# ScalarE's and VectorE's order in the first mixture, the wait of its row loads, and the place of the second norm's pieces

### What is the reference?

```python
disp = jnp.zeros((E, CAP, Cx), x.dtype).at[ids_f, pos_c].add(xr * keep[:, None])
h = jax.nn.relu(jnp.einsum('enc,ech->enh', disp, ew1) + eb1[:, None, :])
eo = jnp.einsum('enh,ehc->enc', h, ew2) + eb2[:, None, :]
y = eo[ids_f, pos_c] * (probs_f * keep)[:, None]
```

```python
hmid = jax.nn.gelu(x @ w1e + b1e, approximate=False)
return (acc + (hmid @ w2e + b2e) * ce[:, None], None)
```

### Which lines change?

In the first mixture ScalarE's `xd_high` of an expert moves from behind the previous hidden layer's four ReLUs into the middle of a later one, and VectorE's `xd_low` goes behind the first eviction of output rows, the low parts of the third and fourth hidden tiles one eviction later. One pair of weight splits moves by an expert. GpSimd ends the stage without a drain, and SyncE waits for the scatters and the last low weights rather than for the end of the stage. In the second mixture the MLP's products and the second norm's pieces come one expert sooner; the transposes that read the norm stay where they are.

```diff
--- before.py
+++ after.py
@@ -447,7 +447,7 @@
                 sp.dma_start(xd[:, bts(k, 2 * NT), :], dv[:, bts(k, 2 * NT), :]).then_inc(s_disp[k], 16)
 
             sp.wait_ge(s_eo, 16 * E0 * NT)
-            sp.wait_ge(stage_done, ended(6))
+            sp.wait_ge(S("e0_low"), at(7))
             yv = y_rows.rearrange("(k n p) c -> k p n c", k=TOP0, p=128)
             for b in range(B):
                 if b >= 2:
@@ -589,7 +589,7 @@
                                             out_offset=bass.IndirectOffsetOnAxis(
                                                 ap=xd[:, ex * NT + t, ID:ID + 1].bitcast(i32), axis=0),
                                             bounds_check=YROWS - 1, oob_is_err=False).then_inc(s_eo, 16)
-            stage_end(pool, 6)
+            pool.sem_inc(stage_done, 1)
 
 
             def write_c(n):
@@ -808,17 +808,18 @@
                     if h < 2:
                         act.wait_ge(S("m0_hid"), at(n))
                         A_(hid_hl[e % 2][:, 0, h, :], hid_full[n % 4], ACT.Copy).then_inc(S("m0_high"), 1)
+                    if h == 1 and 1 <= e < E0 - 1:
+                        xd_high(e + 1)
 
             xd_high(0)
             xd_high(1)
-            for e in range(E0):
+            hidden0(0)
+            for e in range(1, E0):
                 hidden0(e)
-                if e < E0 - 2:
-                    xd_high(e + 2)
-                if e == 0:
+                if e == 1:
                     act.wait_ge(s_scattered[2], 16 * TOP0 * NT)
                     weights0_high(6)
-                if e == 1:
+                if e == 2:
                     weights0_high(7)
             stage_end(act, 6)
             A_(nm7[:, 0:1], epsc[:, 0:1], ACT.Sqrt)
@@ -1284,18 +1285,18 @@
                 if e < E0 - 1:
                     hidden0_low(e + 1, 0)
                     hidden0_low(e + 1, 1)
+                outputs0(e * NT)
                 if e < E0 - 2:
                     xd_low(e + 2)
-                outputs0(e * NT)
+                outputs0(e * NT + 1)
                 if e < E0 - 1:
                     hidden0_low(e + 1, 2)
-                outputs0(e * NT + 1)
+                outputs0(e * NT + 2)
                 if e < E0 - 1:
                     hidden0_low(e + 1, 3)
-                outputs0(e * NT + 2)
                 outputs0(e * NT + 3)
-                if e in (1, 2):
-                    weights0_low(5 + e)
+                if e in (0, 1):
+                    weights0_low(6 + e)
             stage_end(dve, 6)
 
 
@@ -1536,17 +1537,17 @@
                     accumulate(b, e)
                     if b == 0 and e < B - 2:
                         stats_z(e + 2)
-                    if b == 0 and e == 10:
+                    if b == 0 and e == 9:
                         dve.wait_ge(S("z_stats"), at(B - 1))
                         inverse_deviation(mv_z[:, 2 * NT:, 1], r_z[:, 2 * NT:], rz_P[:, 2 * NT:])
-                    if batch_beyond and e == (10 if b else 11):
+                    if batch_beyond and e == (9 if b else 10):
                         normalise11(b + 2)
                     if next_batch:
+                        if e == 6:
+                            add_mlp(b + 1)
                         if e == 7:
-                            add_mlp(b + 1)
+                            inverse_deviation(mv_x[:, :, 1], r_x, rx_P)
                         if e == 8:
-                            inverse_deviation(mv_x[:, :, 1], r_x, rx_P)
-                        if e == 9:
                             normalise12(b + 1)
                         if e == 11:
                             split_x(b + 1)
@@ -1965,9 +1966,9 @@
                             transpose11(b + 1)
                         if e == 2:
                             hidden11(b + 1, 0)
-                        if e == 4:
+                        if e == 3:
                             hidden11(b + 1, 1)
-                        if e == 6:
+                        if e == 5:
                             outputs11(b + 1)
                         if e == 10:
                             transpose12(b + 1)
```

### What did one profiled run look like?

The page is one execution under the profiler, slowest core; times in us unless marked ns, Lnnn a source line. Parts: engine busy times, 40 slices in busy tenths (PEclk is TensorE's granted clock), DMA queues, the critical chain, the costliest instruction groups (busy, mean ns, idle before and its releaser), DMA issues.

```text
span 1050.9 us, 17774 instructions
## 1 busy us (share of the span) xinstructions
PE 837.2 (80%) x5926; PEld 497.6 (47%) x5926; DVE 665.0 (63%) x1980; ACT 620.3 (59%) x927; POOL 601.7 (57%) x382
## 2 busy tenths in 40 slices
PE   1987557559997366707778868999999999999998
PEld 1334112125442244503223335777777777777776
DVE  4419999955655454539478757675757565656564
ACT  1644233313443344408964635988888888888996
POOL 4004999610667423410067784858686867677776
PEclk9989798987999588868989978999999999999999
DMA  4699100016100300032500000000000000000000
GB/s 126 104 118 217 56 0 0 15 34 191 32 12 6 84 8 21 6 116 60 160 0 1 1 0 1 2 12 0 10 0 10 0 10 0 11 0 10 0 11 12
DMA packets 50133, 38.31 MB, mean 36 GB/s; under 512 B 5483, under 2 KB 42078, under 8 KB 50078
## 3 DMA queue, kind: packets, MB, share of 16 engines
q1 hardware_dynamic: 47006, 35.17, 15.0%
q0 software_dynamic: 3072, 2.51, 0.8%
HBM read 18.05 MB, written 14.88 MB: 31 GB/s over the span
## 4 chain that ended last, share of the span: by engine, by line
PE 50%; DVE 11%; issue 5%; ACT 5%; POOL 4%; POOLq 2%; DMA 1%; SPq 1%; DVEq 0%; ACTq 0%
PE PS L1577 47%; DVE resid L1530 2%; PE PS L1584 2%; POOLq L178 2%; POOL disp L571 2%; POOL scratch L599 1%; ACT scratch L838 1%; DVE scratch L1429 1%; DVE scratch L1367 1%; ACT scratch L806 1%; POOL scratch L604 1%; DVE stats L1406 1%; SPq L436 1%; DMA A<-A 1%; DVE resid L1444 0%
## 5 line engine op out<-in xcount | busy, mean ns | idle before, releaser
L646 POOL TENSOR_TENSOR scratch<-scratch 128x1024 f16<-128x1024 f32 x128 | 273.0, 2135 | 112.5 <-ACT scratch L1003 109.6
L1577 PE MATMUL PS<-A,scratch 128*128 128x128 f16 x3456 | 223.3, 222 | 24.2 <-DVE A L1276 24.0
L1577 PEld LDWEIGHTS PS<-A,scratch 128*128 128x128 f16 x3456 | 209.4, 99 | 56.7 <-DVE A L1276 25.8
L1530 DVE SCALAR_TENSOR_TENSOR resid<-PS,coef,resid 128x128 f32<-128x128 f32 x512 | 144.1, 344 | 143.1 <-PE PS L1577 141.1
L1577 PE MATMUL PS<-A 128*128 (+1 forms) x768 | 188.6, 383 | 0.0
L999 ACT ACTIVATE scratch<-PS,cols 128x512 f32<-128x512 f32 x256 | 163.6, 684 | 8.2 <-PE PS L1577 6.3
L1577 PE MATMUL PS<-scratch,ident 128*128 128x512 f32 x176 | 98.7, 685 | 64.9 <-DVE scratch L1130 53.8
L1003 ACT ACTIVATE scratch<-scratch 128x1024 f16<-128x1024 f32 x128 | 135.3, 1057 | 5.2
L534 POOL TENSOR_TENSOR scratch<-A 128x1024 f32<-128x1024 f32 x32 | 76.6, 2405 | 89.4 <-DVE A L1106 76.2
L1577 PEld LDWEIGHTS PS<-A 128*128 128x128 f16 x768 | 72.5, 100 | 72.3 <-issue 10.9
L571 POOL DMA_INDIRECT disp<-A,scratch x64 | 65.0, 1016 | 47.6 <-DVE scratch L1218 29.9
(11 more groups left out here) (279 smaller groups left out, 1305.3 us busy)
## 6 DMA issues: line engine op xcount, KB each, us to landing
A<-A SPq DMA_DIRECT2D x22, 256.0 KB, 5.6
y_rows<-zeros SPq DMA_DIRECT2D x8, 512.0 KB, 6.2
A<-y_rows SPq DMA_DIRECT2D x16, 256.0 KB, 3.5
disp<-zeros SPq DMA_DIRECT2D x4, 528.0 KB, 20.2
A<-disp SPq DMA_DIRECT2D x4, 528.0 KB, 6.0
resid<-in_L_attn_x SPq DMA_DIRECT2D x8, 256.0 KB, 4.6
A<-scratch SPq DMA_DIRECT2D x8, 256.0 KB, 4.4
A<-in_L_ffn_ew SPq DMA_DIRECT2D x1, 2048.0 KB, 12.1
```

What stands on the lines that cost most here:

```text
L646: pool.tensor_tensor(h_low[n % 4], h_full[n % 2], h_high[n % 4], SUB).then_inc(S("m1_low"), 1)
L1530: last = STT(out=resid[:, g, :], in0=bank(4 + e % 2)[:, t * C:(t + 1) * C], scalar=coef[:, t, e:e + 1], in1=resid[:, g, :], op0=MUL, op1=ADD)
L1577: return nc.tensor.matmul(o, l, r, start=start, stop=stop)
```

### How long did it take before?

| | before |
|---|---|
| time, median of three | 1053.74 us |
| profiled execution, its time | 1052.66 us |
| its span in the trace | 1050.9 us |
| TensorE busy | 837.2 us (80%) |
| VectorE busy | 665.0 us (63%) |
| ScalarE busy | 620.3 us (59%) |
| GpSimd busy | 601.7 us (57%) |
| chain that ended last: TensorE | 50% of the span |
| mean granted clock of TensorE | 0.917 |

### What did the forecast say?

The prediction took TensorE's own work to bound a first-mixture cycle once its waits go. Its terms, 24 + 5.7 + 5.5, about 35 us, and half of the clock's part gave 1053.7 - 37 = 1017 us, range 1009 to 1028.

### Did it help?

New time over old: 0.9615, so faster.

| | before | after |
|---|---|---|
| time, median | 1052.56 us (8 runs, 1051.80 to 1053.81) | 1011.63 us (8 runs, 1010.75 to 1016.73) |
| ratio | | 0.9615 (95% interval 0.9600 to 0.9631) |
| profiled execution: time, span | 1052.66, 1050.9 us | 1010.74, 1009.0 us |
| TensorE busy | 837.2 us (80%) | 821.7 us (81%) |
| VectorE busy | 665.0 us | 663.9 us |

The kernel is 40.9 us faster. Three engines did the same busy time as before; TensorE did the same 5,926 products in 15.5 us less. So work was not removed: waits were, and some work ran at a higher clock.

The account below looks back on a forecast made before the run.

Parts of the forecast that it names:

- The mechanism of the first mixture: First mixture: ScalarE's rounding stands ahead of the ReLUs, 6.86 us idle; TensorE waits 24.0 us for VectorE's eviction in ten waits.
- the gaps: First mixture: TensorE's waits in six expert cycles lose some 4 us each; 24 us taken off.
- A cycle: First mixture, one hidden product to the next: from 12.05 us to about TensorE's own work, 6.7 to 7.8 us.
- The clock's part: First mixture: if the granted clock, 0.8 on average, rises as pauses close, 3 to 5 us more; half counted.
- The loads of output rows: After the first mixture's last scatter: without GpSimd's drain the load goes at about 455.4 instead of 461.13, 5.7 us less.
- all on the path: After the first mixture: the whole 5.7 us from earlier row loads shortens the kernel, as everything next reads these rows.
- The second norm: Second mixture: VectorE's pieces one expert sooner remove TensorE's 0.8 us wait a batch, the first batch too: 5 to 6 us.
- The way to the other side: Both mixtures: TensorE waits for delayed low parts, earlier pieces stall accumulation by more than the rest gives; 1057 us, slower 0.02.

### Why was the prediction right in its total, and where two steps missed?

The main cause of the measured 40.9 us is ScalarE's and VectorE's order in the first mixture, ScalarE's above all. Put into the kernel before by itself, the order gave 32.1 us (1052.37 to 1020.31). With only ScalarE's order put back, the changed kernel took 1039.82 us instead of 1011.63; with only VectorE's put back, 1017.05.

**The mechanism of the first mixture: right.** The forecast said that ScalarE's rounding of the rows of a later expert stood in line ahead of the ReLUs and waited for transposes that TensorE makes only after its whole hidden product, and that TensorE then waited for VectorE's eviction. With the old ScalarE order in the changed kernel ScalarE idled 7.20 us at that place and TensorE waited 19.2 us in the stage; with the new one TensorE's waits for evictions fell from 24.0 to 0.5 us. The forecast took 24 us off for the gaps; the idle time of TensorE in this stage fell by 22.4. A cycle was put at 6.7 to 7.8 us and measured 6.04.

**The clock's part: mis-sized.** The forecast counted 2 us, half of 3 to 5, if the clock rose as the gaps closed, and gave no working for the 3 to 5. The same 512 TensorE instructions of the stage took 61.83 us of busy time before and 50.77 now: 11.1 us. Before, TensorE paused some 4 us in each expert's cycle, and the granted clock over the stage averaged 0.81: the hidden product of one expert, twelve matmuls, took 3.38 us, the next 4.17. Now the pauses are gone, the granted clock is 1.00 from 372 us to 407 us, the higher level of 2.4 GHz, and each takes 2.75. With ScalarE's old order put back the pauses came back, the clock was 0.84 and the same instructions took 59.04 us. The waits that VectorE's old order leaves, fifteen of at most 0.8 us, do not bring the clock down: it was 1.00 with them too. The Trainium skill (TensorE: Matmul & The Clock Gate, "What's actually happening") says that the half-rate clock is the default and activity lifts it; by that rule the trace agrees, with 0.81 while the pauses stood and 0.94 without them. The forecast had the mean clock, 0.8, but its own cycle of 6.7 to 7.8 us still held a hidden product of 3.4 to 4.2 us, the length at the lower mean clock. It also read 4.17 us as the product in the cycle of 12.05 us; the product in that cycle took 3.38, and 4.17 is the next one.

**The loads of output rows: the step that failed.** The forecast said that without GpSimd's drain the loads go at about 455.4 us instead of 461.13, "5.7 us less, all on the path". They do go 6.7 us sooner, 2.26 us behind the start of the last scatter, as a scatter lands; the forecast had counted the landing from the end of its issue, 0.97 us later. (The Trainium skill, DMA: Bandwidth & Descriptors, "Anatomy of one DMA — SWDGE (gpsimd) path", gives a fit of 2.0 us and the bytes over 436 thousand a microsecond, which for these 64 KB (128 rows of 128 float32) makes an estimate of 2.15 us; the 2.2 us of the trace before agrees.) But "all on the path" failed, because the time of the drain (the instruction whose completion signals that GpSimd has ended a stage) had only moved. At the end of the second attention GpSimd's next drain, which before let TensorE go on 0.12 us behind GpSimd's last piece, now let it go 7.99 us behind, and TensorE stood 13.3 us instead of 5.5. From the first load to the second mixture the kernel became 6.5 us longer. With the drain and the wait put back it took 1011.20 us, no more than with the change (1011.63): this part is worth nothing as written. With a drain that nobody waits for, placed directly behind the scatters, it does gain, more than its forecast of 5.7: 1004.44 us, 7.2 us less than the changed kernel. The forecast looked only at what the wait held up, not at whether the drain's work would have to be done later.

**The second norm: right, a little small.** The forecast gave 5 to 6 us for removing 0.8 us of waiting in each of six batches and something in the first. Over the whole mixture TensorE's waits were 6.0 us and are none; the second mixture is 7.3 us shorter in the trace, and with the pieces put back the kernel took 1021.03 us. Each closed wait of 0.8 us shortened a batch by 0.94 (from 50.15 to 49.21 us); the forecast had taken only the listed wait.

**The way to the other side did not come.** The forecast's rival was that VectorE's new order makes TensorE wait for the low parts of the third and fourth hidden tiles, and that the earlier pieces stall accumulation. One wait of 1.0 us for a low part at the last expert is all there is of the first. Nor did accumulation stall: TensorE waits for nothing in the second mixture.

So the total, 37 us forecast and 40.9 measured, came as near as it did partly by luck, since two misses went opposite ways: 9.1 us too little for the clock, and 5.5 us too much for the loads (their gain less what it cost later was 0.2 us). The gaps were 1.6 us less than forecast, the second norm 1.8 us more; 37 + 9.1 - 5.5 - 1.6 + 1.8 makes 40.8.

### What carries over to other kernels?

A wait row names the engine that signalled last, not the one whose program order is at fault: follow the releaser back until an engine is found that idles in front of an instruction while its next ones are ready. When waits of some microseconds are to be closed in TensorE's loop at a mean clock of 0.8, price the same products at the full rate as well; here that was a third of the stage's gain (11.1 of 33.5 us). And before a drain is dropped, look for the next drain on that engine: if it stands on the path, put one where the engine has nothing to do.

### What did the runs show of the hardware?

GpSimd's first drain behind its indirect DMAs (the scatters to the experts end without a drain too) lasted until about 7.9 us after the end of GpSimd's last instruction, though a scatter lands within 2.2 us: 453.14 to 461.1 us before, 420.9 to 428.9 with the drain put back, and 575.71 to 583.66 in the changed kernel, 157 us after the last scatter was issued (418.71). In the chain of waits of the changed kernel the last GpSimd pieces and the drain are one step, up to 583.66:

```profile
568.38 15.28 POOLq L178
```

A second drain, behind the same eight pieces but with the first one already done, took about 0.1 us (617.26 to 617.34 before, 576.13 to 576.20 with the unwaited drain). There the same step is:

```profile
568.80 7.40 POOLq L178
```

So time alone does not pay for it; a drain does. What it does in those 7.9 us, and whether it depends on the number of scatters, wasn't tried.
